# Rounded Toeplitz parts loaded by DMA, and VectorE without additions of two SBUF tiles

**Profile.** The page is one execution under the profiler, slowest core; times in us unless marked ns, Lnnn a source line. Parts: engine busy times, 40 slices in busy tenths (PEclk is TensorE's granted clock), DMA queues, the critical chain, the costliest instruction groups (busy, mean ns, idle before and its releaser), DMA issues.

```text
span 1051.1 us, 19009 instructions
## 1 busy us (share of the span) xinstructions
PE 976.6 (93%) x5371; PEld 810.1 (77%) x5371; DVE 1006.9 (96%) x2598; ACT 689.6 (66%) x1019; POOL 779.9 (74%) x646
## 2 busy tenths in 40 slices
PE   8999999999999999999999999999999999999994
PEld 6777787787777777777777777777877877877783
DVE  2899999999999999999999999999999999999997
ACT  3456666666666766766766766766766666666664
POOL 3667877877877877877877877777777778778772
PEclk9999999999999999999999999999999999999997
DMA  7647777777787777777776876777777777777644
GB/s 234 226 168 202 259 234 203 252 235 214 243 239 213 246 230 215 251 225 220 256 219 224 247 227 223 243 208 246 237 212 246 238 206 247 235 207 248 198 140 161
DMA packets 73295, 235.90 MB, mean 224 GB/s; under 512 B 7232, under 2 KB 24128, under 8 KB 65088
## 3 DMA queue, kind: packets, MB, share of 16 engines
q1 hardware_dynamic: 73280, 235.73, 72.8%
HBM read 168.40 MB, written 67.31 MB: 224 GB/s over the span
## 4 chain that ended last, share of the span: by engine, by line
DVE 79%; issue 14%; PE 3%; DVEq 1%; POOL 1%; DMA 1%; ACT 1%; POOLq 0%
DVE stat L701 15%; DVE ul L728 14%; DVE products L690 14%; DVE z_sb L668 14%; DVE stat L646 9%; DVE moment L630 3%; DVE mv L653 2%; PE ps_c L468 1%; DVE toep L718 1%; PE ps_u L468 1%; DVE to_average L656 1%; DVE to_average L634 1%; DVE red L690 1%; DVE veps L621 1%; DVE dev L627 1%
## 5 line engine op out<-in xcount | busy, mean ns | idle before, releaser
L392 POOL TENSOR_TENSOR zl<-z_sb,zh 128x1024 fp32r<-128x1024 f32 x126 | 303.4, 2408 | 205.4 <-ACT zh L460 205.4
L451 ACT ACTIVATE out_sb<-z_sb,shift,gain 128x256 f32<-128x256 f32 x496 | 256.9, 590 | 135.5 <-POOL shift L369 135.5
L377 POOL TENSOR_TENSOR xl<-xt_sb,xh 128x1024 fp32r<-128x1024 f32 x128 | 308.0, 2407 | 15.4 <-ACT xh L413 15.4
L468 PE MATMUL ps_u<-toep,xh 128*128 128x256 f32 x1016 | 239.4, 317 | 34.9 <-DVE ul L728 33.3
L468 PE MATMUL ps_z<-uh,toep 128*128 128x512 f32 x768 | 271.2, 407 | 0.1
L460 ACT ACTIVATE zh<-z_sb 128x1024 fp32r<-128x1024 f32 x128 | 134.7, 1052 | 196.6 <-DVE z_sb L668 196.6
L468 PE MATMUL ps_c<-zh,wh 128*128 128x512 f32 x508 | 208.4, 410 | 22.4 <-POOL zl L392 14.6
L468 PE MATMUL ps_c<-zh,wl 128*128 128x512 f32 x508 | 199.0, 392 | 0.0
L468 PE MATMUL ps_c<-zl,wh 128*128 128x512 f32 x508 | 198.7, 391 | 0.0
L468 PEld LDWEIGHTS ps_u<-toep,xh 128*128 128x128 f32 x1016 | 158.1, 191 | 51.9 <-issue 43.7
L468 PE MATMUL ps_u<-toep_whole,xt_sb 128*128 128x128 f32 x1016 | 195.1, 273 | 0.0
(11 more groups left out here) (66 smaller groups left out, 1125.4 us busy)
## 6 DMA issues: line engine op xcount, KB each, us to landing
xt_sb<-xt_in SPq DMA_DIRECT2D x64, 1024.0 KB, 9.1
x_sb<-x_in SPq DMA_DIRECT2D x128, 512.0 KB, 6.2
out<-out_sb SPq DMA_DIRECT2D x124, 512.0 KB, 3.1
w_sb<-wt_in SPq DMA_DIRECT2D x64, 256.0 KB, 6.5
toep_whole<-filters_padded SPq DMA_DIRECT2D x64, 256.0 KB, 7.1
out<-z_sb SPq DMA_DIRECT2D x4, 512.0 KB, 2.7
par<-params_in SPq DMA_DIRECT2D x1, 224.0 KB, 4.5
par<-params_in SPq DMA_DIRECT2D x1, 194.0 KB, 2.4
```

What stands on the lines that cost most here:

```text
L377: nc.gpsimd.tensor_tensor(xl[:, st.slot(4)], xt_sb[:, r, PAIR * h:PAIR * (h + 1)], xh[:, st.slot(4)].bitcast(F32), ALU.subtract)\
L392: nc.gpsimd.tensor_tensor(zl[:, zs.slot(2)], z_sb[:, r, h], zh[:, zs.slot(2)].bitcast(F32), ALU.subtract)\
L451: last = nc.scalar.activation(to[:, k, b], z_sb[:, r, h, k, b], ACT.Identity, bias=shift[:, r, g:g + 1], scale=gain[:, r])
L468: return nc.tensor.matmul(o, a, b, start=start, stop=stop)
```

**Starting point.**

| what | value |
|---|---|
| time, median of 3 runs (lowest to highest) | 1053.43 us (1052.99 to 1054.06) |
| span of the profiled execution | 1051.1 us |
| TensorE busy, matmuls | 976.6 us (93%) |
| TensorE busy, weight loads (they overlap the matmuls) | 810.1 us (77%) |
| VectorE busy | 1006.9 us (96%) |
| ScalarE busy | 689.6 us (66%) |
| GpSimd busy | 779.9 us (74%) |
| mean busy share of the 16 DMA engines, by the queues | 72.8% |
| first matmul of the first step starts | 20.30 us |
| last matmul of the last `ps_c` starts, and its length | 1036.66 us, 0.40 us |
| share of VectorE in the chain of waits that ended last | 79% |

**Computes.**

```python
# layer 0: a separable 2-d convolution of each of 64 channels, 4 images of 256 x 256
hx = _implicit_filter(z, Xw1, Xb1, Xw2, Xb2, Xw3, Xb3, Xwo, Xfreq, t, deltas)
hy = _implicit_filter(z, Yw1, Yb1, Yw2, Yb2, Yw3, Yb3, Ywo, Yfreq, t, deltas)
k = jnp.transpose(jnp.einsum('ijk,imk->ijmk', hx, hy)[0], (2, 0, 1))
k_f = jnp.fft.rfft2(k, s=(fft_size, fft_size)) / fft_size
u_f = jnp.fft.rfft2(x.astype(jnp.float32), s=(fft_size, fft_size))
y = jnp.fft.irfft2(u_f * k_f, s=(fft_size, fft_size))[..., :L, :L]
x = y + x * bias[:, None, None]
# layer 1
scores = jnp.einsum('bpsd,bptd->bpst', x, x) * inv_dim
red = jnp.sum(scores * weights[None], axis=-1, keepdims=True)
y = x + red
mean = jnp.mean(y, axis=(0, 2, 3), keepdims=True)
var = jnp.var(y, axis=(0, 2, 3), keepdims=True)
y_hat = (y - mean) * jax.lax.rsqrt(var + BN_EPS)
out = y_hat * gamma[None, :, None, None] + beta[None, :, None, None]
```

**Change tried.** The filters are split into their high and low parts once, before the steps, and both are stored to DRAM; the Toeplitz parts of a channel then come by one DMA of 512 KB in the place of 256 KB, and ScalarE and VectorE don't split them. The last 128 columns of `ps_u` become three products of rounded parts in the place of one of whole fp32 operands. The addition of `red` to the means moves from VectorE to GpSimd. The inputs of the averages over the partitions are no longer split: that small matmul is now a plain fp32 one. The gain and an offset are made by VectorE with tensor_scalar, the shift by ScalarE in one activation. The order of the last steps is new too.

```diff
-        pad_dram = nc.dram_tensor("filters_padded", [2, CH, PAD], F32, kind="Internal")
+        pad_dram = nc.dram_tensor("filters_padded", [CH, 2, 2, PAD], F32, kind="Internal")
...
-        toep_whole = sb("toep_whole", [P, XR, 2, SIDE])
-        toep = sb("toep", [P, 2, 2, 2, SIDE], F32R)
+        filt_parts = sb("filt_parts", [P, 2, PAD], F32R)
+        toep = sb("toep", [P, XR, 2, 2, SIDE], F32R)
...
-                src = bass.AP(pad_dram, m * PAD + 1, [[1, P], [CH * PAD, 2], [1, SIDE]])
-                sp.dma_start(toep_whole[:, slot, :, :], src).then_inc(t_landed[slot], 16)
+                src = bass.AP(pad_dram, m * (4 * PAD) + 1, [[1, P], [PAD, 4], [1, SIDE]])
+                sp.dma_start(toep[:, slot, :, :, :].rearrange("p f l w -> p (f l) w").bitcast(F32), src).then_inc(t_landed[slot], 16)
...
+            def shift_means(ms):   # GpSimd
...
+                nc.gpsimd.tensor_tensor(means, means, red[:, r].unsqueeze(2).broadcast_to([P, GROUPS, 2]),
+                                        ALU.add).then_inc(shifted, 1)
...
-                ts = st.trail(LAG_T)
-                if starts(ts):
...
-                    nc.scalar.activation(toep[:, ts.ring(2), :, 0], toep_whole[:, r], ACT.Copy)\
-                        .then_inc(th_ready, 1)
...
+                    nc.scalar.activation(shift[:, r], red[:, r], ACT.Identity, bias=offset[:, r],
+                                         scale=gain[:, r]).then_inc(shift_ready, 1)
...
                             mm(o, xh[:, s, b, 0, rows], toep[:, t, 1, 0, :], True, False)
                             mm(o, xh[:, s, b, 0, rows], toep[:, t, 1, 1, :], False, False)
                             mm(o, xl[:, s, b, 0, rows], toep[:, t, 1, 0, :], False, False)
-                            last = mm(o[:, P:SIDE], xt_sb[:, r, PAIR * us.half() + b, 1, rows],
-                                      toep_whole[:, r, 1, 0:P], False, True)
+                            mm(o[:, P:SIDE], xh[:, s, b, 1, rows], toep[:, t, 1, 0, 0:P], False, False)
+                            mm(o[:, P:SIDE], xh[:, s, b, 1, rows], toep[:, t, 1, 1, 0:P], False, False)
+                            last = mm(o[:, P:SIDE], xl[:, s, b, 1, rows], toep[:, t, 1, 0, 0:P], False, True)
...
-                mm(ps_avg[:, :], ones[:, :], to_average[:, slot], True, True).then_inc(averaged, 1)
+                mm(ps_avg[:, :], ones[:, :].bitcast(F32), avg_in[:, slot, 0:2], True, True)\
+                    .then_inc(averaged, 1)
...
+            nc.vector.tensor_copy(filt_parts[:, 0], filt[:, :]).then_inc(filt_high, 1)
+            dve.wait_ge(filt_high, 1)
+            nc.vector.tensor_tensor(filt_parts[:, 1], filt[:, :], filt_parts[:, 0].bitcast(F32), ALU.subtract)\
+                .then_inc(filt_low, 1)
...
-                nc.vector.scalar_tensor_tensor(out=moment[:, r], in0=dev[:, r], scalar=dev[:, r],
-                                               in1=mv[:, r, 1:2], op0=ALU.mult, op1=ALU.add)\
-                    .then_inc(moment_ready, 1)
...
+                nc.vector.tensor_scalar(avg_in[:, after, 0:1], dev[:, r], dev[:, r], avg_in[:, r, 2:3],
+                                        ALU.mult, ALU.add).then_inc(moment_in, 1)
...
+                nc.vector.tensor_scalar(gain[:, r], rstd[:, r], chan_value(1, vs), None, ALU.mult)\
+                    .then_inc(gain_ready, 1)
...
-                nc.vector.tensor_tensor(
-                    means, means,
-                    red[:, r].unsqueeze(2).broadcast_to([P, GROUPS, 2]),
-                    ALU.add).then_inc(shifted, 1)
...
-                nc.vector.tensor_tensor(to_average[:, r, 1:2], mv[:, r, 0:1],
-                                        to_average[:, r, 0:1].bitcast(F32), ALU.subtract)\
                     .then_inc(mean_in, 1)
...
-                ts = st.trail(LAG_T)
-                if starts(ts):
-                    t = ts.ring(2)
-                    wait_chan(dve, th_ready, ts, 1)
-                    nc.vector.tensor_tensor(toep[:, t, :, 1], toep_whole[:, ts.ring(XR)],
-                                            toep[:, t, :, 0].bitcast(F32), ALU.subtract)\
-                        .then_inc(tl_ready, 1)
```

More of the change, by code:

```diff
@@ L42 @@
 LOAD_AHEAD = 4
-LAG_T = 1
 LAG_W, LAG_U, LAG_Z, LAG_RED = 2, 2, 3, 4
 LAG_MEAN = 6
-LAG_SPREAD, LAG_NORM = 7, 9
+LAG_SPREAD, LAG_POWER, LAG_NORM = 7, 9, 10
 LAG_LOAD_XT, LAG_LOAD_T, LAG_LOAD_W, LAG_LOAD_X = 1, 3, 3, 5
@@ L175, in build @@
         stat = sb("stat", [P, XR, GROUPS, 6])
-        mv = sb("mv", [P, XR, 2])
+        avg_in = sb("avg_in", [P, XR, 3])
+        neg_mean = sb("neg_mean", [P, XR, 1])
         dev = sb("dev", [P, XR, 1])
-        moment = sb("moment", [P, XR, 1])
-        to_average = sb("to_average", [P, XR, 4], F32R)
-        averages = sb("averages", [P, XR, 2])
+        spacer = sb("spacer", [P, 1])
         veps = sb("veps", [P, XR, 1])
@@ L185, in build @@
         gain = sb("gain", [P, XR, 1])
-        spacer = sb("spacer", [P, 1])
-        centred = sb("centred", [P, XR, GROUPS])
-        shift0 = sb("shift0", [P, XR, GROUPS])
+        offset = sb("offset", [P, XR, 1])
         shift = sb("shift", [P, XR, GROUPS])
@@ L202, in build @@
         ps_c = ps("ps_c", [P, BLOCKS, PAIR, SIDE])
-        ps_avg = ps("ps_avg", [P, 4])
+        ps_avg = ps("ps_avg", [P, 2])
         first_landed = sem("first_landed")
@@ L212, in build @@
         filt_ready = sem("filt_ready")
+        filt_high = sem("filt_high")
+        filt_low = sem("filt_low")
         filt_stored = sem("filt_stored")
@@ L217, in build @@
         w_landed = [sem(f"w_landed{i}") for i in range(2)]
-        th_ready = sem("th_ready")
-        tl_ready = sem("tl_ready")
         xh_ready = sem("xh_ready")
@@ L234, in build @@
         shifted = sem("shifted")
-        mv_ready = sem("mv_ready")
-        mean_high = sem("mean_high")
         mean_in = sem("mean_in")
         averaged = sem("averaged")
-        averages_ready = sem("averages_ready")
+        neg_mean_ready = sem("neg_mean_ready")
+        averages_read = sem("averages_read")
+        rstd_ready = sem("rstd_ready")
         dev_ready = sem("dev_ready")
-        moment_ready = sem("moment_ready")
-        moment_high = sem("moment_high")
         moment_in = sem("moment_in")
-        veps_ready = sem("veps_ready")
-        rstd_ready = sem("rstd_ready")
         gain_ready = sem("gain_ready")
-        centred_ready = sem("centred_ready")
-        shift0_ready = sem("shift0_ready")
+        offset_ready = sem("offset_ready")
         shift_ready = sem("shift_ready")
@@ L251, in build @@
         last_done = sem("last_done")
+        last_done_act = sem("last_done_act")
+        last_shift = sem("last_shift")
         stored = [sem(f"stored{h}") for h in range(2)]
@@ L293, in _ @@
             load_xt(1, 1)
[L295 to L298, removed]
+            sp.wait_ge(filt_high, 1)
+            sp.wait_ge(filt_low, 1)
+            for f in range(2):
+                sp.dma_start(pad_dram[:, f, :, :].rearrange("c l n -> c (l n)"),
+                             filt_parts[CH * f:CH * (f + 1)].rearrange("p l n -> p (l n)").bitcast(F32))\
+                    .then_inc(filt_stored, 16)
+            sp.wait_ge(filt_stored, 32)
             def stage(st):
@@ L305, in stage @@
                     normed = z_sb[:, done.ring(XR), h] if ending(done, 4) else out_sb[:, h]
-                    if ending(done, 3):
-                        sp.wait_ge(last_done, done.number() - (PAIRS - 3) + 1)
+                    if ending(done, 2):
+                        sp.wait_ge(last_done, done.number() - (PAIRS - 2) + 1)
+                        sp.wait_ge(last_done_act, done.number() - (PAIRS - 2) + 1)
                     else:
@@ L315, in stage @@
                 if starts(ts):
-                    wait(sp, u_done, ts, -2 * XR + 2)
+                    wait(sp, y_done, ts, -2 * XR + 2)
                     load_toeplitz(ts.channel(), ts.ring(XR))
@@ L342, in _ @@
             nc.gpsimd.memset(minus_half[:, :], -0.5).then_inc(const_ready, 1)
-            nc.gpsimd.memset(to_average[:, :, :].bitcast(F32), 0.0).then_inc(const_ready, 1)
+            nc.gpsimd.memset(avg_in[:, :, :], 0.0).then_inc(const_ready, 1)
             pool.wait_ge(const_ready, 4)
-            def stage(st):
[L349 to L371, removed]
@@ new lines, in shift_means, with inverse_deviation @@
+            def shift_means(ms):
+                r = ms.ring(XR)
+                wait(pool, red_ready, ms, 2)
+                wait(pool, bn_ready, ms, 2)
+                means = stat[:, r].rearrange("p g (h s) -> p g h s", h=2)[:, :, :, 1]
+                nc.gpsimd.tensor_tensor(means, means, red[:, r].unsqueeze(2).broadcast_to([P, GROUPS, 2]),
+                                        ALU.add).then_inc(shifted, 1)
+            def inverse_deviation(vs, reads):
+                r = vs.ring(XR)
+                pool.wait_ge(averages_read, reads)
```

(161 more changed lines are left out.)

**Estimate beforehand.** VectorE was taken to bound the kernel at 1006.9 of 1051.1 us, then TensorE; turns growing to 8.05 us add 14 us, 2 to 4 us come back, giving 1058 us, range 1000 to 1072.

**Outcome.** Change in run time: -2.5%.

The changed kernel takes 1027.42 us (median of 4 runs, 1026.59 to 1027.71) against 1053.23 us; the ratio is 0.9752, with a 95% interval of 0.9738 to 0.9766. It is faster by 25.8 us. The profiled execution has a span of 1025.7 us.

A forecast was written before the change was run, and what follows sets the result against it.

The forecast's parts named there:

- the two ways that the forecast describes: For the whole kernel: longer TensorE turns giving 1058 us, or turns staying at 7.59 us, near 1006 us; faster 0.42, slower 0.48.
- VectorE leaves the path, about 2 us less work a step: On VectorE, losing an addition, a one-column subtraction and the Toeplitz split saves about 4 us a channel, leaving about 6 us a step.
- TensorE then sets the pace: With VectorE off the path and GpSimd and ScalarE below 6.5 us a step, TensorE's turn sets the time.
- A 128-column rounded product holds TensorE as long as a 256-column one, 0.116 us, through its weight load; ps_u grows by 0.46 us a turn.: In ps_u's four groups, five records become six; each added record costs 0.116 us, 0.46 us a turn.
- An undisturbed turn of before is 7.59 us, all of it TensorE's work.: In the kernel before, ps_u 2.31, ps_z 2.46 and ps_c 2.82 us make TensorE's own turn of 7.59 us.
- the gain with TensorE's work unchanged: Over 128 steps, going from 7.94 to 7.59 us a step would gain some 0.35 us each, 45 us.
- So a turn becomes 8.05 us, 14 us more in all.: With ps_u's growth, TensorE's turn goes to 8.05 us, 0.11 us over today's 7.94, +14 us over 128 steps.
- Start and end give back 2 to 4 us.: Shorter averages and normalization at the end were to give back 2 to 4 us.
- The way to the other side, 1006 us, by 128-column products at half the time.: In ps_u, three 128-column products cost no more than the two passes; turn stays 7.59 us, time near 1006 us; faster 0.42.

**Why the prediction was wrong.**

In this kernel a turn is TensorE's work on one step: the product groups ps_u (convolution along one axis), ps_z (along the other) and ps_c (row sums). The main cause of the measured outcome is that VectorE held the kernel before through two tiny instructions a channel, an addition of 16 columns and a subtraction of one, that took 1.6 us each because they waited for GpSimd. Taking them away made the kernel run at TensorE's own turn of 7.65 us instead of VectorE's 7.94. Replacing the subtraction alone in the kernel before, by a form with one SBUF input (which leaves out the low part of the mean), brought it from 1053.43 to 962.69 us. The addition was not moved alone. The part of the change in ps_u gives much of that gain back: with the last 128 columns made as one plain product again, the changed kernel takes 972.25 us instead of 1027.42. So the whole change is about 81 us off for the rest of it (1053.4 to 972.3), and 55 us on for the three rounded products. Even without these three products the whole change gives less than the one replaced instruction: 972.25 us is 9.6 us more than 962.69. A part of this is the averages' product, which the change makes from plain fp32 operands: it holds TensorE for 0.14 us a channel instead of 0.03, an estimate of 7 us over 64 channels from these rows. The rest was not taken apart.

The forecast was 1058 us, slower; the kernel is faster by 25.8 us. The measured 1027 us lies inside the stated range of 1000 to 1072 us by luck: neither of the two ways that the forecast describes leads there. Point by point:

- **VectorE leaves the path, about 2 us less work a step.** Right. Its busy time fell by 243 us, 1.9 us a step, and its share of the chain of waits from 79% to 2%.
- **TensorE then sets the pace.** Right: 98% busy and 95% of the chain.
- **A 128-column rounded product holds TensorE as long as a 256-column one, 0.116 us, through its weight load; ps_u grows by 0.46 us a turn.** Nearly right. The third product measured 0.106 to 0.108 us a group, 0.42 to 0.43 us a turn. Widening the three products of each group to 256 columns added only 14.0 us, while narrowing the weights of two of them from 128 to 64 columns took off 27.7 us with nothing else changed. The Trainium skill, TensorE: Matmul & The Clock Gate, section "LDWEIGHTS (loading the stationary operand)", gives a load as about its columns divided by 1.2, in ns: an estimate of 107 ns for 128 columns, with which the measured 106 to 108 ns agree. The loads' own records are longer, about 190 ns, and overlap the products.
- **An undisturbed turn of before is 7.59 us, all of it TensorE's work.** This is the step that failed. The turn held 0.40 us of waiting. With VectorE relieved by the one instruction, the same products take 7.19 us. So the gain with TensorE's work unchanged was put at 45 us and measured 81 (972.25 us with the last columns as before). The largest piece of the wait, 0.30 us, stood between ps_z and ps_c: the first ps_c product started 0.53 us after the last ps_z product, where such products follow each other in 0.23, because zl, the low part that GpSimd makes for ps_c, ended only 0.15 us before. The other 0.10 us lies within ps_c, 2.82 us against the 2.72 of the changed kernel, mostly behind its first product. It could be read from the trace, in the start-to-start times and in 71.3 us of "issue" idle time ahead of ps_c's weight loads. The rows of the matmuls name only 14.6 us of waiting for zl, in 69 cases, since the draining product covers most of it.
- **So a turn becomes 8.05 us, 14 us more in all.** Wrong by that 0.40 us a turn. The three rounded products, put alone into the kernel before, went into its waiting time and cost 1.5 us (1054.96 us). From the measured parts, 7.19 + 0.42 for the third product + about 0.05 for the averages' product is 7.66 us, against the 7.65 seen. From the first ps_z of the kernel to the last, the changed kernel takes 36.0 us less (965.98 against 1001.94).
- **Start and end give back 2 to 4 us.** Wrong in direction: together they take 10.6 us more. The first ps_u starts 2.3 us later. From there to the first ps_z it takes 9.70 us instead of 4.95, and 4.1 us of that are seven groups at half pace. From the last ps_z to the last product of ps_c it takes 13.48 us instead of 9.47: the last ps_c waits 3.24 us for VectorE instead of 0.91, and then starts its products 0.43 us apart instead of 0.23. Only what follows is shorter, by 0.5 us. With the -36.0 us between the first and the last ps_z this gives -25.4 us, the difference of the two spans.
- **The way to the other side, 1006 us, by 128-column products at half the time.** The time ended on that side, but not by that way: those products do cost about what was said.

**What to carry to other kernels.**

Where an engine looks like a close second behind the bottleneck, don't take the shortest turn on the trace for its own work: add up start-to-start times of products at full pace, and count each longer hand-over between groups as a wait until it is shown not to be. An instruction of VectorE that lasts ten times its shortest case, and each time ends when one of GpSimd ends, is most likely a wait; give it a form with one SBUF input or move it before touching anything larger. Splitting a matmul into narrower ones cost by the number of products with their weight loads here, so price it by a record at pace and not by its columns; it was nearly free (1.5 us instead of 55) while another engine held the kernel.

**What the runs showed of the hardware.**

- A VectorE subtraction of one column per partition took 158 ns at best and 1706 ns in the median case beside GpSimd's subtractions; in the form with one SBUF input it took 154 ns. 64 of them were worth 90.7 us. Their excess in time is 64 x 1468 ns = 94 us, but the gain also ends where TensorE's own turn begins: 128 x (7.94 - 7.19) = 96 us.
- An fp32r product with 128 weight columns takes 0.11 us from start to start when it streams 128 columns, and 0.12 us when it streams 256. A weight load of 64 columns is recorded at 135 ns, one of 128 at 188 ns. A plain fp32 product of 128 columns takes two records of about the same 0.11 us. The Trainium skill, TensorE: Matmul & The Clock Gate, section "Back-to-back issue gap", has about 81 ns for 128 columns in a sustained stream of loads and products; the fp32r products here went at 0.11 us, and the measurement decides.
- After 3.92 us without work ahead of the first step, TensorE started at a group of 1.28 us and went on at 0.64 to 0.69 us only after 31.57 us. The granted clock was 0.50 from 22.5 to 31.5 us: it ran at 1.2 GHz and not at 2.4, and seven groups at 1.28 us cost about 4 us. The kernel before had been without work for 1.52 us there and kept 1.00. Near the end, after a wait of 3.24 us, the clock was 0.55 from 1007.5 to 1011.3 us; the kernel before waited 0.91 us and kept 1.00. What made it fall was not tested by itself.
